# Factorization-machine kernel: two groups in one transfer, twice in a round of six slots, and the last group's squares between the dense layers

## What was changed

The ring has six slots of 8464 bytes, without padding between them, in place of four, and goes round four times in place of six. Four transfers fill it: slots 0 and 1 in one, slots 2 and 3 in one (rows of 16928 bytes), slots 4 and 5 in one each. A transfer of two groups is issued when both its slots are free, and both its groups wait for one semaphore. The first transfer brings the first group as well. At the end, three of the single end chunks are multiplied in two halves of 256 samples on two tiles each, in place of four quarters on four tiles. The squares of the last group no longer go into `emb` ahead of the last end chunks: they become 16 row products of 128 samples into `fin`, half of them ahead of the dense layers and half between and after them, and two row products of the ends move behind the layers.

```diff
-STRIDE = -(-ROW // P) * P
-RING = 4
-LAPS = 6
+RING = 6
+LAPS = 4
+
+FILLS = ((0, 2), (2, 2), (4, 1), (5, 1))
+FILL_OF = (0, 0, 1, 1, 2, 3)
...
-FIRST = HEAD * B + GW + ENDS * W
+FIRST = HEAD * B + GW + ROW + ENDS * W
...
         def slot_row(r, a, b):
-            at = (r - 1) % RING * STRIDE
+            at = (r - 2) % RING * ROW
             return xw[:, at + a:at + b]
...
-            for n in range(1, GROUPS):
-                if n >= RING:
-                    sp.wait_ge(embedded, n - RING + 1)
-                    sp.wait_ge(act_squared, n - RING + 2)
-                    sp.wait_ge(dve_squared, n - RING + 2)
-                sp.dma_start(slot_row(n % RING, 0, ROW), groups[n - 1, :, 0:ROW]).then_inc(loaded[n % RING], 16)
+            for lap in range(LAPS):
+                for f, (r, n) in enumerate(FILLS):
+                    if lap == 0 and f == 0:
+                        continue
+                    if lap > 0:
+                        last = (lap - 1) * RING + r + n
+                        sp.wait_ge(embedded, last)
+                        sp.wait_ge(act_squared, last + 1)
+                        sp.wait_ge(dve_squared, last + 1)
+                    source = twos[lap * 2 + r // 2 - 1] if n == 2 else singles[lap * 2 + r - 4]
+                    sp.dma_start(slot_row(r, 0, n * ROW), source).then_inc(loaded[f], 16)
...
-                    pe.wait_ge(loaded[r], (lap + 1) * 16)
+                    pe.wait_ge(loaded[FILL_OF[r]], (lap + 1) * 16)
...
-            def end_products(t):
+            def end_halves(t):
+
                 pe.wait_ge(end_loaded[t], 16)
-                return by_quarters(emb, W, end_weights[:, t * W:(t + 1) * W], xe[:, t, :])
+                for h in range(2):
+                    tile = (2 * t + h) % TILES
+                    half = slice(h * HALF, (h + 1) * HALF)
+                    add(emb[QUAD * tile:QUAD * tile + W, half], end_weights[:, t * W:(t + 1) * W], xe[:, t, half])
...
+            def group_squares(c):
+                row_product(fin, lambda q: squares_weights(RING - 1, c)[:, W:ROWS],
+                            lambda q: sq[:, RING - 1, c * B + q * BLOCK:c * B + (q + 1) * BLOCK])
+
...
-            end_products(0)
-            end_products(1)
+            for t in range(ENDS - 1):
+                end_halves(t)
+            pe.wait_ge(end_loaded[ENDS - 1], 16)
+            by_quarters(emb, W, end_weights[:, (ENDS - 1) * W:ENDS * W], xe[:, ENDS - 1, :]).then_inc(embedded, 1)
+
+
             pe.wait_ge(act_squared, GROUPS + 1)
             pe.wait_ge(dve_squared, GROUPS + 1)
             pe.wait_ge(g_done, GROUPS + 1)
-            square_products(RING - 1)
-            end_products(2)
-            end_products(3).then_inc(embedded, 1)
-
-
+            group_squares(0)
+            group_squares(1)
+            pe.wait_ge(par_loaded, 16)
+            for q in range(TILES):
+                first_layer(q)
+            row_product(sums, lambda q: par[:, C_SUMS:C_SUMS + 2], quarters(emb_sb), 2).then_inc(sums_done, 1)
+            second_layer(0)
+            second_layer(1)
+            group_squares(2)
+            second_layer(2)
+            second_layer(3)
+            group_squares(3)
             pe.wait_ge(end_g, 1)
             pe.wait_ge(end_squared, 2)
             row_product(fin, lambda q: ge[:, 2:3], quarters(sqe[:, 2, :]))
-            pe.wait_ge(par_loaded, 16)
             pe.wait_ge(ends_added, 1)
             row_product(fin, lambda q: par[:, C_ONE:C_ONE + 1], quarters(part[:, 1, :]))
-            for q in range(TILES):
-                first_layer(q)
-            row_product(sums, lambda q: par[:, C_SUMS:C_SUMS + 2], quarters(emb_sb), 2).then_inc(sums_done, 1)
-            for q in range(TILES):
-                second_layer(q)
```

More of the change, by code:

```diff
@@ L57, with build @@
 C_ALL = C_ONE + 1
-FIRST = HEAD * B + GW + ENDS * W
-END_W = (RING - 1) * STRIDE + ROW
-SPACE = -(-(END_W + ENDS * W) // P) * P
+FIRST = HEAD * B + GW + ROW + ENDS * W
+END_W = RING * ROW
 ONE_LIN, ONE = 30, 31
-def build(nc, first, groups, ends, params, out):
+def build(nc, twos, singles, first, ends, params, out):
     with ExitStack() as ctx:
@@ L78, in build @@
         ge = sb("ge", [P, QUAD])
-        xw = sb("xw", [P, SPACE])
+        xw = sb("xw", [P, END_W + ENDS * W])
         xe = sb("xe", [P, ENDS, B])
@@ L107, in build @@
         fin = psum("fin", [P, B])
-        loaded = [sem(f"loaded{r}") for r in range(RING)]
+        loaded = [sem(f"loaded{r}") for r, _ in FILLS]
         par_loaded = sem("par_loaded")
@@ L197, in _ @@
                 for r in range(RING):
-                    act.wait_ge(loaded[r], (lap + 1) * 16)
+                    act.wait_ge(loaded[FILL_OF[r]], (lap + 1) * 16)
                     act.wait_ge(squares_used, lap * RING + r + 1)
@@ L239, in _ @@
                 for r in range(RING):
-                    dve.wait_ge(loaded[r], (lap + 1) * 16)
+                    dve.wait_ge(loaded[FILL_OF[r]], (lap + 1) * 16)
                     dve.wait_ge(squares_used, lap * RING + r + 1)
@@ L380 @@
     full = looped + ENDS * P
-    groups = np.zeros((GROUPS - 1, P, STRIDE), np.float32)
-    groups[:, :, 0:XW] = xt[:looped].reshape(GROUPS - 1, GROUP, P, B).transpose(0, 2, 1, 3).reshape(GROUPS - 1, P, XW)
-    groups[:, :, XW:ROW] = weights[:looped].reshape(GROUPS - 1, GROUP, P, W).transpose(0, 2, 1, 3).reshape(GROUPS - 1, P, GW)
+    groups = np.concatenate([
+        xt[:looped].reshape(GROUPS - 1, GROUP, P, B).transpose(0, 2, 1, 3).reshape(GROUPS - 1, P, XW),
+        weights[:looped].reshape(GROUPS - 1, GROUP, P, W).transpose(0, 2, 1, 3).reshape(GROUPS - 1, P, GW)], axis=2)
+    starts = [(lap * RING + r, n) for lap in range(LAPS) for r, n in FILLS][1:]
+    twos = np.stack([np.concatenate([groups[n - 1], groups[n]], axis=1) for n, count in starts if count == 2])
+    singles = np.stack([groups[n - 1] for n, count in starts if count == 1])
     ends = np.ascontiguousarray(xt[looped:full]).reshape(ENDS, P, B)
     first = np.zeros((P, FIRST), np.float32)
+    first[:, HEAD * B + GW:HEAD * B + GW + ROW] = groups[0]
     first[:, FIRST - ENDS * W:FIRST] = weights[looped:full].reshape(ENDS, P, W).transpose(1, 0, 2).reshape(P, ENDS * W)
@@ L410 @@
     nc = bacc.Bacc("TRN2", target_bir_lowering=False, num_devices=1)
-    arrays = {"first": first, "groups": groups, "ends": ends, "params": params}
+    arrays = {"twos": twos, "singles": singles, "first": first, "ends": ends, "params": params}
     args = [nc.dram_tensor(name, a.shape, F32, kind="ExternalInput").ap() for name, a in arrays.items()]
```

## The program it belongs to

```python
x_reg = input_data @ W_lin.T + b_lin                 # input_data 512 x 12500
emb = input_data @ factors                           # factors 12500 x 16
sum_squared = jnp.square(emb.sum(axis=1))
squared_sum = (jnp.square(input_data) @ jnp.square(factors)).sum(axis=1)
h = jax.nn.relu(emb @ W1.T + b1)                     # 128 units
h = jax.nn.relu(h @ W2.T + b2)                       # 64 units
dnn_out = h @ W3.T + b3
x = x_reg + 0.5 * (sum_squared - squared_sum)[:, None] + dnn_out
x = 0.5 + jax.nn.sigmoid(x) * 5.0                    # output: 512 numbers
```

## Where the time went without the edit

| | |
|---|---|
| time, median of 3 runs | 74.3 us (74.22 to 74.35) |
| the profiled execution's own time | 74.4 us |
| its span in the profile | 72.6 us |
| granted TensorE clock, mean | 1.0 (full) |
| PE (TensorE matmul) busy | 57.4 us, 79% |
| VectorE busy | 37.4 us, 51% |
| ScalarE busy | 35.3 us, 49% |
| moved by DMA | 26.69 MB, mean 368 GB/s |

### Its profile

The page is one execution under the profiler, slowest core; times in us unless marked ns, Lnnn a source line. Parts: engine busy times, 40 slices in busy tenths (PEclk is TensorE's granted clock), DMA queues, the critical chain, the costliest instruction groups (busy, mean ns, idle before and its releaser), DMA issues.

```text
span 72.6 us, 1415 instructions
## 1 busy us (share of the span) xinstructions
PE 57.4 (79%) x523; PEld 11.0 (15%) x523; DVE 37.4 (51%) x87; ACT 35.3 (49%) x37; POOL 2.1 (3%) x8
## 2 busy tenths in 40 slices
PE   0799978779779777977977887797797789799940
PEld 0212101010110100101010010111101001034910
DVE  4655562474375257347436635733753562489520
ACT  5262562464266257336526624633652572486630
POOL 7400000000000000000000000000000000000000
DMA  1999999999999999999999999999999999993000
GB/s 13 345 399 424 424 424 429 410 429 424 415 420 434 410 420 420 424 420 415 420 429 415 415 420 424 424 415 420 424 415 424 429 410 420 387 409 100 0 0 1
DMA packets 4185, 26.69 MB, mean 368 GB/s; under 512 B 468, under 2 KB 600, under 8 KB 1240
## 3 DMA queue, kind: packets, MB, share of 16 engines
q1 hardware_dynamic: 4184, 26.67, 89.5%
HBM read 26.66 MB, written 0.00 MB: 367 GB/s over the span
## 4 chain that ended last, share of the span: by engine, by line
DMA 59%; DVE 17%; PE 17%; issue 2%; ACT 0%; DVEq 0%; SPq 0%
DMA xw<-groups 59%; PE emb L277 14%; DVE sq L248 8%; DVE fsq L221 2%; DVE gz L246 2%; PE fin L277 2%; DVE sq L228 2%; PE h L328 1%; DVE ones L225 1%; DVE line L267 1%; DVE s L270 0%; ACT sig L216 0%; DVE zeros L223 0%; PE sums L277 0%; DVE y L272 0%
## 5 line engine op out<-in xcount | busy, mean ns | idle before, releaser
L200 ACT ACTIVATE sq<-xw 128x1280 f32<-128x1280 f32 x24 | 30.5, 1270 | 32.3 <-PE emb L277 27.5
L277 PE MATMUL emb<-sq,gz 128*18 128x512 f32 x200 | 27.2, 614 | 10.3 <-DVE sq L248 9.7
L277 PE MATMUL emb<-xw 128*17 128x512 f32 x192 | 26.0, 615 | 0.3
L248 DVE TENSOR_TENSOR sq<-xw 128x768 f32<-128x768 f32 x24 | 22.8, 949 | 0.0
L221 DVE SCALAR_TENSOR_TENSOR fsq<-xw 128x64 f32<-128x64 f32 x24 | 5.4, 225 | 28.1 <-PE emb L277 25.9
L277 PEld LDWEIGHTS emb<-sq,gz 128*18 128x18 f32 x200 | 4.2, 96 | 31.9 <-ACT sq L200 30.7
L277 PEld LDWEIGHTS emb<-xw 128*17 128x17 f32 x192 | 3.4, 96 | 22.5 <-DMA xw<-groups 20.8
L246 DVE TENSOR_REDUCE gz<-fsq 128x4 f32<-128x64 f32 x24 | 5.3, 222 | 0.8
L281 PE MATMUL sums<-zeros 32*128 32x128 bf16 x1 | 0.3, 284 | 1.8 <-DVE pick L227 1.8
L193 ACT ACT_TABLE_LOAD x1 | 1.3, 1283 | 0.7 <-PEq L410 0.7
L277 PE MATMUL emb<-xe,xw 128*17 128x128 f32 x32 | 1.4, 274 | 0.0
(11 more groups left out here) (42 smaller groups left out, 13.0 us busy)
## 6 DMA issues: line engine op xcount, KB each, us to landing
xw<-groups SPq DMA_DIRECT2D x23, 1058.0 KB, 8.8
xe<-ends SPq DMA_DIRECT2D x4, 256.0 KB, 9.3
xw<-first SPq DMA_DIRECT2D x1, 580.0 KB, 3.5
par<-params SPq DMA_DIRECT2D x1, 102.0 KB, 9.3
out<-y SPq DMA_DIRECT2D x1, 2.0 KB
```

Of the source, the lines that this page charges most:

```text
L200: nc.scalar.activation(sq[:, r, 0:SHARE], samples(r, 0, SHARE), ACT.Square).then_inc(act_squared, 1)
L248: nc.vector.tensor_tensor(sq[:, r, SHARE:XW], x, x, ALU.mult).then_inc(dve_squared, 1)
L277: return nc.tensor.matmul(acc, weights, data, start=False, stop=True, skip_group_check=True)
```

## On the chip

The edit cost 2.0% of the run time.

| | before | changed |
|---|---|---|
| time, median | 74.32 us (74.22 to 74.38) | 75.81 us (75.62 to 76.26) |
| ratio | | 1.0204, 95% interval 1.0183 to 1.0226 |
| span of the profiled execution | 72.6 us | 73.8 us |
| granted TensorE clock, mean | 1.0 | 0.931 |

The account below looks back on a forecast made before the run. DMA was taken to set the loop's pace, at 2.58 us a group; 74.3 + 0.65 (late `emb`) + 0.9 (squares behind it) - 0.3 (wider rows) = 75.5 us, between 74.0 and 76.2, with chance 0.74 for slower.

Parts of the forecast that it names:

- TensorE falls behind with the pairs and has `emb` 0.65 us late: End of loading: six sets of 1.05 us without pause after the last pair bring `emb` to 67.35 us against 66.71.
- The last squares behind `emb` add about 0.9 us: Tail: the last group's squares, one set of 1.05 us, follow `emb`; TensorE has hardly any gap there, so +0.9 us.
- Wider rows gain 0.3 us: Loading loop: wider rows save only cost per row and per transfer, half a per cent, 0.3 us over seven pairs.
- The rival, a gain of 2 to 3% on the transfers: Loading: fewer, longer rows and fewer completions bring landings 1.9 us forward, about 73.9 us; chance of a faster kernel 0.2.

## Looking back

### Why the prediction came out near the time, and which of its steps were wrong

Below, `emb` is the bank that gathers the products of the samples and `fin` the one that the sigmoid reads; each is ready when its last product is done.

**The forecast of 75.5 us came near the measured 75.81 by luck.** Its terms added up to +1.25 us. Without the transfer of instructions told next, the same terms come to +0.24 us: -0.27 us up to `emb` in place of +0.35, and +0.51 us behind it in place of +0.9. That transfer, which the forecast did not have, gave the other 1.00 us.

**The main cause of the loss was not in the prediction.** The loop of the changed kernel has six slots, and on TensorE its code reaches to instruction 228 of the program in place of 160. With the loop there, a transfer of 16 KB of instructions falls into the loading, at 50.85 us. It holds one of the 16 DMA engines for 1.06 us, and the data packet behind it took 0.5 us longer than others (1.14 against 0.63 to 0.64 us). The kernel waits for all 16 reports of a transfer, so landings from there on are late: fifteen engines had the last pair at 58.02 us, the sixteenth at 59.20 us, which is where the chain has the landing. The sixteenth stays 1.07 to 1.21 us behind in all nine transfers to the end. That it never catches up would follow if its share of every transfer is fixed and all engines are busy (their busy share from 50 to 62 us was 1.00); the share itself no run here tests. That the packet is the cause is shown from both sides: the kernel before, with nothing added but 33 idle matmuls that move its loop down to end at instruction 226, took 75.69 us against 74.37 (ratio 1.017) and has the packet at 45.24 us; the changed kernel with its loop cut to end at 168, by leaving out most of the products of the squares in it, took 74.63 us against 75.81 and has none before 66 us.

The packet has 16384 bytes in the trace and a queue of its own, q8. It did not hold up TensorE itself: in the kernel before with its loop moved down, TensorE's sets keep their pace over the packet (they start at 44.50, 45.55 and 47.07 us), but the loads land 1.3 us late.

**"TensorE falls behind with the pairs and has `emb` 0.65 us late": wrong step, size right by accident.** `emb` was 0.73 us late (67.44 against 66.71 us), but TensorE had not fallen behind: in front of the last end chunks it waited 1.1 us for DMA. I had taken 1.05 us for a set of products from a row where the set stood alone. Back to back, sets start every 0.86 us (13.46, 14.32, 15.18 us), as the rows of two sets overlap by 0.18 us. Six sets are 1.1 us shorter than I counted. With the shorter loop, and so without the instruction transfer in the loading, `emb` was ready at 66.44 us, 0.27 us earlier than before, and TensorE waited 1.2 us for the end chunks. Only with the old order of the tail put back (75.69 us) did TensorE run without a pause up to `emb`, and it then had it 0.60 us later than the changed kernel, at 68.04 us.

**"The last squares behind `emb` add about 0.9 us": right mechanism, too large.** From `emb` to the end of `fin` it is 71.21 - 67.44 = 3.77 us against 69.97 - 66.71 = 3.26 us: +0.51 us. In before TensorE had waited 0.4 us there for VectorE's square of the sums (view of waits, 48 to 74 us):

```profile
PEld fin L277 <- DVE s L270: 0.4, 1, 0.4
```

With more products it does not wait there at all, so close to half of the 0.9 us went into a gap, where I had seen hardly any. With the 16 row products of the squares left out (75.47 us) `emb` to `fin` took 3.42 us, so the products themselves cost 0.35 of the 0.51 us; the other 0.16 us no run takes apart.

**"Wider rows gain 0.3 us": right in kind, somewhat low.** Six groups took 15.25 us with pairs against 15.47 us before (6 x 2.578), 0.22 us a lap. A row of 16928 bytes took an engine 0.632 us, 0.316 a group, against 0.324 for a row of 8464 bytes in before (medians of the packets). In the kernel with the short loop the last pair landed 0.37 us before its time in the old one (58.12 against 58.49 us), although the larger first transfer had landed 0.5 us later (7.33 us against 6.83 for the same group before). With all transfers single, the changed kernel was 0.43 us slower (76.24 us), part of it because the instruction packet cost more there.

**The rival, a gain of 2 to 3% on the transfers, did not happen:** the gain per group was 1.4% (15.25 against 15.47 us for six), more than the half per cent of the forecast and less than the rival's.

The sum of what was measured in the traces: -0.27 us (up to `emb`, without the instruction transfer) + 1.00 us (that transfer, 67.44 - 66.44) + 0.51 us (tail) = +1.24 us, which is 71.21 - 69.97. The timed median moved by 1.49 us; the launches of the changed kernel spread from 75.62 to 76.26 us, and the profiled one (75.63 us) was among the fastest. What made some of them 0.6 us longer no trace here shows. The lag behind the packet does differ between profiled executions of kernels that have it: 0.75 to 0.87 us with the squares of the last group left out, 1.07 to 1.21 us in the changed kernel, up to 1.45 us with all transfers single.

**The clock is no cause.** The granted clock was 0.50 of full in three stretches of the changed kernel (from 22.7, 39.7 and 53.4 us on, 3.4 us each): the first two began within 2 us after TensorE had waited 2.00 and 2.47 us for a pair, the third during a wait of 3.55 us. With all transfers single the clock was full in the profiled execution (mean 1.0), and the kernel took 76.24 us; with the short loop it was 0.50 too, for 3.4 us from 38.4 us on, and the kernel took 74.63 us.

**Open:** what exactly asks for the packet. The packet came at the beginning of the fourth lap of four with six slots, and of the fifth of six in the old loop moved down, and not in the first laps, although the same code ran in them. That it depends on where the loop's code lies is shown; neither the length of the program (468, 508 and 532 instructions had it in the loop, 536 with the old place of the loop did not), nor the ring, nor the pairs decide it. The number of instructions that TensorE has run does not decide it alone either: it was about 640 in both kernels when the packet came (22 + 3 x 207, and 88 + 4 x 139), and the kernel before passes 640 in its fifth lap without a packet. Where between an end at 168 and one at 226 it begins no run shows.

### What to carry to other kernels

In a kernel at the limit of its DMA engines, look in the DMA view for an instruction packet inside the loading stretch, and see whether the sixteenth report of the transfers after it falls behind the fifteenth: here a loop with longer code cost a microsecond that no engine's row shows. Take the cost of a set of matmuls from the distance of two starts, not from the length of one that stands alone. And when a forecast comes true, check its terms one by one: here two terms that were too large and one that was missing gave nearly the right sum.

### What the runs showed of the hardware that was not expected

- One instruction packet of 16 KB in the loading stretch delays one of 16 DMA engines, and with it every landing to the end. The packet took 1.06 to 1.07 us and the data packet behind it 0.5 us more than others; the sixteenth report then lay 0.75 to 1.45 us behind the fifteenth in the five kernels that had it. In the kernel before with its loop moved, landings took 8.76, 10.20, then again 8.78 us, with every later one 1.3 us behind.
- It came and went with the place of TensorE's loop in the program (ending at 226 and 228: there; at 160 and 168: not).
- With four of six groups in rows of 16928 bytes a group took 2.54 us, against 2.58 us with all rows of 8464 bytes. Six slots of unpadded rows alone changed little before the packet: with single transfers a lap of six groups took 15.4 us, against 15.47 before.
